# Adding the residual to the Mamba output on VectorE instead of TensorE and ScalarE

### Which function is being tuned?

```python
x = x + 0.5 * ffn(layernorm(x))          # mixture of experts, 64 experts, 3 per token
x = x + mamba(layernorm(x))
x = x + 0.5 * ffn(layernorm(x))          # the same weights again

def mamba(x):
    raw, gate = split(x @ W_in)                       # 256 channels each
    h = silu(causal_conv(raw, conv_w) + conv_b)       # 4 taps
    ts, B, C = split(h @ W_x)
    dt = softplus(ts @ W_dt + b_dt)
    state[t] = exp(dt * A) * state[t - 1] + dt * B * h    # 16 states per channel
    y = einsum(state, C) + h * D
    return (y * silu(gate)) @ W_out
```

### What does the change do?

The product with the identity and ScalarE's copy are taken out. VectorE adds PSUM bank 7 to X in place, in step 8 of the next pass, after the taps of that step; for the last pass this is after `y_out` in VectorE's program and ahead of the rest of the layer norm statistics. The output product now starts each of its accumulation groups itself. The waits on `x` elsewhere now refer to VectorE's addition.

```diff
-            def residual(q):
+            def out_bank_free(q):
                 wait(e, "dtuT", min(2 * NQ, 2 * q + 6))
                 wait(e, "x", q)
...
-                nc.tensor.matmul(ps[:, 7, :], ident[:, :], X[:, 4 * q:4 * q + 4, :].rearrange("p j d -> p (j d)"),
-                                 start=True, stop=False)
...
                         last = nc.tensor.matmul(ps[:, 7, P * j:P * j + P],
                                                 SG[q % 2][:, h, P * j:P * j + P],
-                                                Wout[:, h, :], start=False, stop=(j == 3 and h == C2 - 1))
+                                                Wout[:, h, :], start=(h == 0), stop=(h == C2 - 1))
...
-            def x_copy(q):
-                wait(e, "o_psum", q + 1)
-                nc.scalar.activation(X[:, 4 * q:4 * q + 4, :].rearrange("p j d -> p (j d)"), ps[:, 7, :], ACT.Copy)\
-                    .then_inc(M("x"), 1)
...
-                    if n == 9 and q >= 1:
-                        x_copy(q - 1)
...
             nc.scalar.preload_act_table_set("sqrt_and_others")
-            x_copy(NQ - 1)
...
+            def x_out(q):
+                wait(e, "o_psum", q + 1)
+                x = X[:, 4 * q:4 * q + 4, :].rearrange("p j d -> p (j d)")
+                nc.vector.tensor_tensor(x, x, ps[:, 7, :], ALU.add).then_inc(M("x"), 1)
...
                     if 6 <= n <= 8 and front:
                         for m in range(2 * n - 12, 2 * n - 10):
                             tap(f, m // 3, m % 3)
+                    if n == 8 and prev:
+                        x_out(q - 1)
```

More of the change, by code:

```diff
@@ L978, in out_proj @@
                     if q < NQ - 1:
-                        residual(q)
+                        out_bank_free(q)
                     wait(e, "y", 2 * q + 2)
@@ L1028, in mamba_tensor @@
                         if q == NQ:
-                            residual(q - 1)
+                            out_bank_free(q - 1)
                         sum_states(q - 1, 1, 1, 0)
```

### What did one profiled run look like?

The page is one execution under the profiler, slowest core; times in us unless marked ns, Lnnn a source line. Parts: engine busy times, 40 slices in busy tenths (PEclk is TensorE's granted clock), DMA queues, the critical chain, the costliest instruction groups (busy, mean ns, idle before and its releaser), DMA issues.

```text
span 770.4 us, 27786 instructions
## 1 busy us (share of the span) xinstructions
PE 664.6 (86%) x11802; PEld 397.8 (52%) x11802; DVE 586.9 (76%) x994; ACT 424.6 (55%) x831; POOL 472.8 (61%) x310
## 2 busy tenths in 40 slices
PE   6718999998877999999999999998989349999957
PEld 2605555567654445454554545454546135555547
DVE  7894555552699999899999989999998974555525
ACT  2400555551789879777787977776634103444420
POOL 3003666630149998989989898999961006666420
PEclk8857999999999899999999999999998759999979
DMA  8996999808194244543444454434009997998448
GB/s 271 401 331 191 359 370 335 266 28 308 53 215 91 60 92 87 121 70 88 83 101 95 89 117 70 114 51 108 3 3 325 381 278 237 379 373 263 148 135 318
DMA packets 136982, 142.65 MB, mean 185 GB/s; under 512 B 59364, under 2 KB 84590, under 8 KB 135585
## 3 DMA queue, kind: packets, MB, share of 16 engines
q1 hardware_dynamic: 132448, 128.56, 56.1%
q0 software_dynamic: 4416, 12.39, 4.4%
HBM read 112.02 MB, written 27.57 MB: 181 GB/s over the span
## 4 chain that ended last, share of the span: by engine, by line
PE 36%; POOL 29%; issue 16%; DVE 12%; DMA 4%; SPq 1%; ACT 1%; POOLq 0%; DVEq 0%; ACTq 0%
POOL BIG L1402 27%; PE ps L551 8%; PE ps L578 8%; PE ps L561 6%; PE ps L605 3%; PE ps L541 2%; DMA BIG<-y_dram 2%; DVE BIG L1320 2%; PE ps L519 2%; DVE stack L617 1%; PE ps L574 1%; PE ps L484 1%; POOL state_more L1409 1%; DVE BIG L661 1%; PE ps L472 1%
## 5 line engine op out<-in xcount | busy, mean ns | idle before, releaser
L1402 POOL TENSOR_TENSOR BIG<-BIG,R 128x1024 f32<-128x1024 f32 x127 | 299.7, 2385 | 27.9 <-DVE BIG L1320 26.9
L1320 DVE TENSOR_TENSOR_SCAN BIG<-BIG,ps 128x1024 f32<-128x1024 f32 x128 | 285.8, 2271 | 8.4 <-PE ps L939 4.9
L939 PE MATMUL ps<-BIG,stack 64*32 64x128 f32 x8192 | 153.0, 277 | 25.1 <-DVE BIG L1320 21.6
L939 PEld LDWEIGHTS ps<-BIG,stack 64*32 64x32 f32 x8192 | 116.5, 106 | 103.7 <-DVE BIG L1320 60.7
L775 POOL DMA_INDIRECT R<-xn_dram,tok_idx x64 | 65.2, 1018 | 90.6 <-DVE row_idx L708 70.8
L786 POOL DMA_INDIRECT y_dram<-BIG,row_idx x64 | 64.6, 1010 | 63.5 <-DVE BIG L732 54.9
L717 DVE COPY BIG<-ps 128x512 f32<-128x512 f32 x64 | 44.3, 692 | 69.3 <-PE ps L551 69.3
L423 ACT ACTIVATE BIG<-BIG 128x512 f32<-128x512 f32 x64 | 40.4, 631 | 97.0 <-DVE BIG L724 97.0
L1190 ACT ACTIVATE BIG<-R,An 128x510 f32<-128x510 f32 x128 | 83.2, 710 | 5.9 <-DVE BIG L1320 5.8
L1190 ACT ACTIVATE BIG<-BIG,An 128x510 f32<-128x510 f32 x128 | 82.6, 709 | 1.4 <-DMA BIG<-dt_dram 1.3
L961 PE MATMUL ps<-BIG,fold 128*32 128x512 f32 x512 | 70.6, 612 | 0.9 <-issue 0.8
(11 more groups left out here) (187 smaller groups left out, 926.3 us busy)
## 6 DMA issues: line engine op xcount, KB each, us to landing
BIG<-in_L_ffn_w SPq DMA_DIRECT2D x120, 512.0 KB, 6.3
y_dram<-zeros SPq DMA_DIRECT2D x6, 2048.0 KB, 16.4
BIG<-y_dram SPq DMA_DIRECT2D x18, 512.0 KB, 9.1
BIG<-dt_dram SPq DMA_DIRECT2D x32, 256.0 KB, 4.6
R<-c_dram SPq DMA_DIRECT2D x32, 256.0 KB, 4.6
R<-dt_dram SPq DMA_DIRECT2D x32, 256.0 KB, 4.6
xn_dram<-R POOLq DMA_DIRECT2D x2, 2048.0 KB, 11.0
dt_dram<-state_more SPq DMA_DIRECT2D x16, 256.0 KB, 2.1
```

The costliest lines, as they stand in the source:

```text
L939: last = nc.tensor.matmul(ps[CW * slot:CW * slot + CW, 2 * (st % 2) + b, :] .rearrange("p (g k s) -> p k g s", g=2, k=4)[:, k], dT[q % 2][ ...
L1320: nc.vector.tensor_tensor_scan(state[st % 3], dA[:, st % 6].rearrange("p b g t -> p (b g t)"), ps[:, u:u + 2, :].rearrange("p b n -> p (b ...
L1402: nc.gpsimd.tensor_tensor(prod[st % RP], state[st % 3].rearrange("p (b g t) -> p b g t", b=2, g=2), Cf[q % 2][:, 2 * gp:2 * gp + 2].rearra ...
```

### What were the times without the change?

| | |
|---|---|
| time, median of 3 runs | 771.55 us (769.9 to 775.65) |
| profiled execution, its own time | 772.13 us |
| span of its trace | 770.4 us |
| PE busy | 664.6 us (86%) |
| DVE busy | 586.9 us (76%) |
| ACT busy | 424.6 us (55%) |
| POOL busy | 472.8 us (61%) |
| one pass, 430 to 475 us: DVE, POOL, PE, ACT busy | 42.40, 41.07, 42.04, 35.99 us |
| scans, L1320, x128 | 285.8 us, 2271 ns each |
| products with C, L1402, x127 | 299.7 us, 2385 ns each |

### Did it help?

New time over old: 1.0093, so slower.

The kernel with the change takes 777.64 us (median of 18 runs, 773.9 to 782.64). The kernel before, run beside it, takes 771.67 us (18 runs, 767.92 to 775.65). The ratio is 1.0093, with a 95% interval of 1.0074 to 1.0113. Of 771.67 us that is 7.2 us (5.7 to 8.7). Ratios leave out one run as slow, 780.37 us of the kernel with the last addition moved, since it lies over 1.5% above the fastest of its kernel; runs of the change up to 782.65 us are counted in.

A forecast was written before the change was run, and what follows sets the result against it. VectorE and GpSimd were taken to share the scan stage's limit: scans pace the tap steps, then GpSimd's products run back to back. 771.55 + 3.35 (five passes with taps) + 0.9 (end) = 775.8 us, range 772.0 to 780.0.

The forecast's parts named there:

- its term for the passes with taps: Passes 1 to 5: VectorE's addition before scan 9 delays GpSimd's next product 0.67 us each, not taken back: 3.35 us.
- its term for the end: End of scan stage: last addition makes VectorE 2.9 us late; TensorE's clock-keeping products hide most, leaving 0.9 us.
- The removed product and copy end no wait: Scan stage: removing TensorE's 1.13 us identity product and ScalarE's 0.6 us copy ends no wait, so nothing is credited.
- 0 for passes 6 and 7: Passes without taps: GpSimd runs six products with no idle time while VectorE is ahead, so additions cost 0.
- The way that was named for a clearly slower kernel: Seven passes pay 4.7 us, waits in two 2.0, the end 2.9: 781.1 us; over 1% slower had chance 0.11.

The follow-up runs named there:

- the change, first trace: The unaltered change, 18 runs, against the kernel before: 777.64 us, ratio 1.0093; the traced execution took 782.55 us.
- the change, second trace: The unaltered change run again, 12 runs, against the kernel before: 775.55 us, ratio 1.0076; the traced execution took 778.13 us.

### Why the time rose, and where the prediction was right or wrong

The cause that is shown, and half of the loss or more, is the queue of VectorE at the end of the scan stage. The last addition stood ahead of 20 tiles' layer norm statistics and had to wait for the last output product, 2.14 us, plus 0.69 us of its own, though 16 of these tiles had long been complete. With this one addition alone on VectorE the kernel lost 3.8 us (1.5 to 6.2), half of the 7.2 us of the whole change. With all eight on VectorE but the last one moved behind the statistics of those 16 tiles, it lost only 1.6 us (-0.7 to 4.0). The other seven additions lost 3.7 us (1.6 to 5.7); how they did is shown only in part.

Three stretches of each traced execution, in us, show where the time went. The five passes with convolution taps run from VectorE's gate product in step 2 of pass 1 to that in step 2 of pass 6. The last two passes run from the gate product in step 11 of pass 5 to that in step 11 of pass 7, and overlap the first stretch by some 19 us. The end runs from the last gate product to the last index of the routing (`row_idx`), which the gather of the experts' tokens waits for.

| traced execution | five passes with taps | last two passes | end |
|---|---|---|---|
| before | 222.91 | 78.33 | 58.36 |
| the change, first trace | 227.25 | 83.14 | 61.05 |
| the change, second trace | 223.03 | 80.56 | 59.38 |
| last addition alone on VectorE | 223.94 | 77.41 | 61.37 |
| the other seven on VectorE | 222.98 | 81.73 | 56.54 |
| no addition, product and copy left out | 222.05 | 80.07 | 56.53 |
| all eight, the last one moved back in the queue | 224.41 | 78.91 | 57.38 |
| only the five between taps on VectorE | 225.03 | 78.08 | 56.53 |

The end takes 59.38 to 61.37 us in the three executions with the addition ahead of the statistics, and 56.53 or 56.54 us in the three that hold no addition there and ran it at full clock. That is 2.85 us for the late statistics, and 1.7 to 2.0 us more in the two executions in which the clock fell behind them.

The forecast was 775.8 us, or 4.3 us more, in a range of 772 to 780; 777.64 us came, with a ratio that stands for 7.2 us. The side and the range were right and the sum was too small. That it came so near is partly luck, since its term for the passes with taps is probably too large and its term for the end is too small. Term by term:

- *The removed product and copy end no wait, so they are worth nothing.* Right within what the times can show: with both taken out and no addition in their place the kernel took 770.60 us against 770.68 us, a ratio of 0.9987 (0.9963 to 1.0011). The traces hint at a small return all the same. At the start of passes 4 and 5 VectorE waited 0.48 to 0.65 us for ScalarE's part of softplus in the two traces in which ScalarE still made the copies, and 0.30 or 0.31 us in the six in which it didn't.
- *0.67 us for each of the five passes with taps, 3.35 us.* The mechanism is there. The addition takes 0.68 us, and GpSimd's idle time ahead of the scan behind it grew from 1.24 to 1.83 us in each such pass. But with these five additions alone the kernel lost 1.2 us (-1.2 to 3.5), so the sum of five is probably too large. The forecast said that nothing before the next taps takes the delay back. The five passes took 223.0 to 227.3 us in the five traces with these additions and 222.1 to 223.9 us in the three without. The means are 1.6 us apart, and both groups scatter by more than that. What gives the delay back is not settled; part of it may be the shorter wait for ScalarE just named.
- *0 for passes 6 and 7, since GpSimd runs without idle time while VectorE is ahead.* Wrong as an argument; whether it is wrong in its result stays open. That GpSimd is never idle says that VectorE isn't late, not by how much it is early. VectorE had to spend 0.69 us on the addition and 0.16 to 0.71 us waiting for the output product, which is only just ready in step 8 when no taps stand before it. In three of four traces with these additions GpSimd idled for 2.2 to 4.5 us in a row of products that had no gap before, and the two passes lasted 80.6 to 83.1 us. In the three traces with the old way in these passes they lasted 77.4 to 78.3 us. But in the fourth with the additions, where TensorE's own stop was 0.73 us, GpSimd idled for 0.56 us and the passes lasted 78.9 us; and a kernel with no addition at all, with a stop of 1.74 us, took 80.1 us for them too. So the additions may cost what they take from the lead that had covered TensorE's stops, or the stops may be longer once the product with the identity is gone. Taking these two back to the old way moved the loss of the seven additions from 3.7 us (1.6 to 5.7) to 1.2 us (-1.2 to 3.5), a difference that is within the uncertainty of both.
- *2.9 us late at the end, of which TensorE's clock-keeping products hide all but 0.9 us.* The first half was exact: normalising started 2.84 us later. The second half was the step that failed most. In the trace of before, the clock-keeping products ran at a granted clock of 0.50, took 5.3 us and ended at 588.26, when the transposes' input was long there. In the second trace of the change they took 5.28 us again, and only there the forecast size fits: against before the logits start 0.75 us later and the routing ends 1.02 us later. In other executions the same twelve products run at full clock in 2.76 us, and nothing hides behind them: the kernels without the late statistics then finish the routing 2.85 us sooner than the change does. With the last addition alone on VectorE the late input left TensorE idle for 2.43 us, and its clock fell to 0.50, so that the next logit products took 1.97 us instead of 1.10 us. That kernel lost 3.8 us (1.5 to 6.2), not 0.9.

The way that was named for a clearly slower kernel, all passes paying and the 2.9 us at the end paid in full, 781.1 us, had the end right: against the executions that ran it at full clock it was paid in full. The passes with taps paid less than that way said, and what passes 6 and 7 paid is open.

The stops of TensorE that a single trace shows, 2.77 us with a low clock behind it, were not the main cause. With the product and the copy taken out and no addition, TensorE stopped for 1.74 us, the clock behind it fell to 0.50, and that execution took 772.04 us, 1.4 us above the median of before. Long executions have a share all the same: 11 of the 30 runs of the change took 779.7 us or more, against 2 of the 60 of the five other kernels and none of the 76 of before. Without them the change is still 4.9 us slower in the first set of runs and 4.2 us in the second. One long execution was traced, the one with the stop of 2.77 us; whether the stop makes the others long is not shown.

### What carries over to other kernels?

An operation that waits for another engine blocks everything behind it in its queue. When work moves to another engine, look at what stands behind its new place, and put it behind all work that needs neither its input nor its output; here that was worth 2.0 to 4.0 us in the traces, and 4.2 us (0.6 to 7.9) in the times, for one 0.69 us addition. An engine without idle time tells nothing of how much slack its supplier has: count the supplier's own work per period against it. And slack that exists because another engine ran at half clock in one trace isn't slack; look at a second trace before crediting it.

### What did the runs show of the hardware that was not expected?

The same twelve 128x512 bf16 products ahead of the transposes took 5.3 us in one trace and 2.76 us in others, by the granted clock of that execution (0.50 or 1.00). Even two executions of the very same kernel differ: 4.14 us in the first trace of the change, 5.28 us in the second. And TensorE can stop in the middle of a group of equal products, waiting for nothing that the profile shows: for 0.3 to 2.77 us, one to three times in the last two passes of each of the eight traces. The clock behind it was 0.58 and 0.57 after the longest, 0.50 and 0.70 after the 1.74 us of the kernel without an addition, and 1.00 after the 1.64 us of the second trace of the change and the 1.35 us of before. The place of a stop goes with the program. In five traces of four kernels, all without the product with the identity in passes 6 and 7, one stop stands between the 59th and the 60th product of the same group of 64, 0.73 to 2.77 us long. In the trace of before and in that with the last addition alone it stands 99 of these products later, 1.35 and 1.14 us long. What TensorE waits for there was not tried.
